# A 16-head attention on one core: scores of two query tiles per block instead of one

### What is the reference?

```python
scale = 1 / sqrt(64)
q = einsum('bsd,hdk->bhsk', x, w_q)      # k and v alike
scores = einsum('bhqk,bhmk->bhqm', q, k) * scale
weights = softmax(scores, axis=-1)
z = einsum('bhqm,bhmk->bhqk', weights, v)
z = transpose(z, (0, 2, 1, 3)).reshape(b, s, h * dk)
return x + einsum('bse,ed->bsd', z, w_o)
```

### What was edited?

In TensorE's step the scores of tiles 0 and 1 are made in one block at its start, and those of tiles 2 and 3 in one block in its middle; the turning, projecting and weighing stand between the blocks in their former order. VectorE and ScalarE get new orders to go with it. ScalarE does the exponentials of a tile ahead of the turned copy and of the projection's copy; VectorE does `split_low` of q after the maximum of tile 1, where it stood ahead of it. GpSimd and the DMA queue are unchanged, and so are all semaphore waits, buffers and instructions; only their order differs.

```diff
--- before.py
+++ after.py
@@ -241,21 +241,23 @@
             last.then_inc(y_ready, 1)
 
         def step(n, u, past, more):
-            for t in range(TILES):
-                scores(n, u, t, past == 0 and t < 2)
-                if t < 2:
-                    if past >= 1:
-                        turn_probs(n - 1, t + 2, False)
-                    if more:
-                        project(n + 1, 1 - u, t)
-                    if t == 1 and past >= 2:
-                        project_out(n - 2)
-                else:
-                    turn_probs(n, t - 2, past == 0 and t == 2)
-                    if past >= 1:
-                        weigh_v(n - 1, 1 - u, t - 2, past == 1)
-                    if t == 3 and more:
-                        project(n + 1, 1 - u, 2)
+            for t in range(2):
+                scores(n, u, t, past == 0)
+            for t in range(2):
+                if past >= 1:
+                    turn_probs(n - 1, t + 2, False)
+                if more:
+                    project(n + 1, 1 - u, t)
+            if past >= 2:
+                project_out(n - 2)
+            for t in range(2, TILES):
+                scores(n, u, t, False)
+            for t in range(2):
+                turn_probs(n, t, past == 0 and t == 0)
+                if past >= 1:
+                    weigh_v(n - 1, 1 - u, t, past == 1)
+            if more:
+                project(n + 1, 1 - u, 2)
 
         for which in range(3):
             project(0, 0, which)
@@ -316,22 +318,29 @@
             nc.vector.tensor_tensor(acc, bank[:, HEADS_OUT, :], acc, ALU.add).then_inc(y_taken, 1)
 
         def step(n, u, past, more):
-            for t in range(TILES):
-                if more and 1 <= t <= 2:
-                    split_low(n + 1, 1 - u, t - 1)
-                row_max(n, t)
-                if t > 0:
-                    reciprocal(n, t - 1)
-                elif past >= 1:
-                    reciprocal(n - 1, TILES - 1)
-                if t >= 2:
-                    take_ptA(n, u, t - 2)
-                elif past >= 1:
-                    take_ptA(n - 1, 1 - u, t + 2)
-                if t == 0 and past >= 2:
-                    take_z(n - 2)
-                if t == 1 and past >= 2:
-                    add_y(n - 2, isinstance(n, int) and n == 2)
+            row_max(n, 0)
+            if past >= 1:
+                reciprocal(n - 1, TILES - 1)
+            if past >= 2:
+                take_z(n - 2)
+            if past >= 1:
+                take_ptA(n - 1, 1 - u, 2)
+            row_max(n, 1)
+            reciprocal(n, 0)
+            if more:
+                split_low(n + 1, 1 - u, 0)
+            if past >= 1:
+                take_ptA(n - 1, 1 - u, 3)
+            if more:
+                split_low(n + 1, 1 - u, 1)
+            reciprocal(n, 1)
+            if past >= 2:
+                add_y(n - 2, isinstance(n, int) and n == 2)
+            row_max(n, 2)
+            take_ptA(n, u, 0)
+            row_max(n, 3)
+            reciprocal(n, 2)
+            take_ptA(n, u, 1)
 
         for which in range(2):
             split_low(0, 0, which)
@@ -385,16 +394,17 @@
             last.then_inc(exp_done, 1)
 
         def step(n, u, past, more):
-            for t in range(TILES):
-                if t >= 2:
-                    take_ptB(n, u, t - 2)
-                elif past >= 1:
+            for t in range(2):
+                exponent(n, t)
+                if past >= 1:
                     take_ptB(n - 1, 1 - u, t + 2)
-                if more and t < 2:
+                if more:
                     take_projection(n + 1, 1 - u, t)
-                exponent(n, t)
-                if more and t == 3:
-                    take_projection(n + 1, 1 - u, 2)
+            for t in range(2):
+                exponent(n, t + 2)
+                take_ptB(n, u, t)
+            if more:
+                take_projection(n + 1, 1 - u, 2)
 
         for which in range(3):
             take_projection(0, 0, which)
```

### What does the profiler show before the change?

One profiled execution on the slowest core, in us unless ns is written; L12 is line 12 of the kernel. 1 busy time (PEld: TensorE's weight loads), 2 busy tenths in 40 slices (PEclk: granted clock), 3 DMA queues, 4 the chain that ended last, 5 costly groups with the idle time before them and its releaser, 6 DMA issues. The chain is left out here.

```text
span 3759.1 us, 81281 instructions
## 1 busy us (share of the span) xinstructions
PE 3364.1 (89%) x26048; PEld 2135.8 (57%) x26048; DVE 2419.6 (64%) x4524; ACT 2243.3 (60%) x6041; POOL 2116.6 (56%) x2856
## 2 busy tenths in 40 slices
PE   7999999999999999999964888888878888888882
PEld 4666666666666666666632555555555555555551
DVE  4666666666666666666664666666656666666755
ACT  5666666666666666666643555665555655655651
POOL 3555555555555555555523666666656666666650
PEclk9999999999999999999987999999999999999996
DMA  3010010010000100100101110111110111110101
GB/s 98 29 34 29 29 34 29 31 33 29 32 31 29 34 29 29 34 29 29 34 5 46 26 25 13 25 25 25 25 32 24 26 25 25 25 24 13 25 20 45
DMA packets 110332, 111.77 MB, mean 30 GB/s; under 512 B 15922, under 2 KB 85084, under 8 KB 108252
## 3 DMA queue, kind: packets, MB, share of 16 engines
q1 hardware_dynamic: 110300, 111.38, 10.8%
HBM read 10.69 MB, written 4.19 MB: 4 GB/s over the span
## 5 line engine op out<-in xcount | busy, mean ns | idle before, releaser
L424 POOL TENSOR_SCALAR probs<-probs,rec 128x512 f32<-128x512 f32 x1024 | 696.8, 693 | 812.1 <-DVE rec L298 812.1
L293 DVE TENSOR_REDUCE negmax<-bank 128x2 f32<-128x1024 f32 x512 | 624.6, 1220 | 559.2 <-PE bank L206 559.2
L383 ACT ACTIVATE probs<-bank,negmax 128x512 f32<-128x512 f32 x1024 | 691.9, 684 | 23.5 <-DVE negmax L293 14.6
L377 ACT ACTIVATE probsT<-bank 128x512 f32<-128x512 f32 x512 | 305.7, 597 | 482.6 <-PE bank L216 482.2
L216 PE MATMUL bank<-ident,probs 128*128 128x128 f32 x4096 | 560.4, 280 | 2.6 <-POOL probs L424 2.0
L216 PEld LDWEIGHTS bank<-ident,probs 128*128 128x128 f32 x4096 | 438.2, 141 | 192.3 <-POOL probs L424 98.0
L206 PE MATMUL bank<-kT,qT 64*128 64x512 f32 x3072 | 499.1, 428 | 0.0
L229 PE MATMUL bank<-probsT,v 128*64 128x512 f32 x2048 | 495.8, 605 | 0.9 <-DVE resid L316 0.9
L1262 POOL TENSOR_TENSOR probs<-probs,rec 128x1024 f32<-128x1024 f32 x128 | 242.8, 1897 | 326.3 <-DVE rec L1119 326.3
L206 PEld LDWEIGHTS bank<-kT,qT 64*128 64x128 f32 x3072 | 256.2, 185 | 200.1 <-issue 150.6
L989 ACT ACTIVATE probs<-bank,negmax 128x128 f32<-128x128 f32 x1024 | 359.3, 381 | 5.8 <-DVE negmax L1113 4.7
(11 more groups left out here) (110 smaller groups left out, 5972.4 us busy)
## 6 DMA issues: line engine op xcount, KB each, us to landing
x_slot<-xT SPq DMA_DIRECT2D x128, 256.0 KB, 2.3
w_slot<-w_all SPq DMA_DIRECT2D x128, 192.0 KB, 2.4
v_mix<-v SPq DMA_DIRECT2D x32, 512.0 KB, 4.5
v_mix<-v SPq DMA_DIRECT2D x32, 384.0 KB, 6.3
x_slot<-work SPq DMA_DIRECT2D x32, 256.0 KB, 5.3
probsT<-in_L_attn_x SPq DMA_DIRECT2D x8, 512.0 KB, 7.3
out<-resid SPq DMA_DIRECT2D x2, 2048.0 KB, 8.7
wqkv_l<-in_L_ffn_wqkv SPq DMA_DIRECT2D x2, 768.0 KB, 6.4
```

What stands on the lines that cost most here:

```text
L293: nc.vector.tensor_reduce(negmax[:, t, :], bank[:, 2 * (t % 2):2 * (t % 2) + 2, :], AX_X, ALU.max, negate=True).then_inc(max_ready, 1)
L377: nc.scalar.activation(probsT[:, u, 1, :, t * P:(t + 1) * P], bank[:, 5, :].rearrange("p (k q) -> p k q", q=P), ACT.Copy).then_inc(ptB_tak ...
L383: last = nc.scalar.activation(probs[:, t, h, :], bank[:, 2 * (t % 2) + h, :], ACT.Exp, bias=negmax[:, t, h:h + 1], accum_out=sums[:, t, h: ...
L424: nc.gpsimd.tensor_scalar(probs[:, t, h, :], probs[:, t, h, :], rec[:, t, h:h + 1], 1.0, ALU.mult, ALU.mult).then_inc(normed, 1)
```

### How long did it take before?

| | |
|---|---|
| time, median of 3 runs | 3760.88 us (3759.45 to 3760.99) |
| profiled execution, span | 3759.1 us |
| busy in the span: TensorE, VectorE, ScalarE, GpSimd | 89%, 64%, 60%, 56% |
| busy from 500 to 1500 us, in the first attention: the same engines | 100.0%, 66.6%, 65.2%, 56.3% |
| mean granted TensorE clock, whole span | 0.976 |

### What did the forecast say?

TensorE was taken as the bound: a chain 1.35 us longer a step, less 0.25 us guessed back from joined blocks, leaves 1.1 us; times 128 is 140 us, giving 3900 us, range 3835 to 3950.

### Did it help?

The kernel now needs 3.1% more time.

The changed kernel takes 3877.85 us (median, 3876.35 to 3879.59) against 3760.93 us in the same session: a ratio of 1.0312, 95% interval 1.0297 to 1.0327, or 116.9 us more. The prediction was 3900 us, slower, with a range of 3835 to 3950.

A forecast was written before the change was run, and what follows sets the result against it.

The forecast's parts named there:

- Bound by TensorE, so holes are paid in full: Where the change acts, TensorE is busy 1000.00 of 1000 us, so any hole the new order leaves there costs full time.
- The chain to the k projection: First to third score block: 5.73 us up to the second projection, plus 1.76 for both projections: 7.49, 1.35 more than before.
- The two exponentials: ScalarE's exponentials of tile 0, a term of the wait ahead of the second projection, put at 1.45 us.
- The turned copy: ScalarE's copy between the exponentials and the q copy, put at 0.60 us, with as much for the q copy.
- VectorE's own chain: Two maxima, two copies and the split in the first half, claimed some 0.3 us shorter and hidden.
- a small hole would do if ScalarE got to the q copy earlier: First half of the step: an earlier q copy would leave only a small hole, but ScalarE's order is fixed.
- What the joined blocks give back: Two score blocks back to back on TensorE may return 0.25 us a step, a guess the rows don't price.
- The other half of the step: The remaining 8.66 us of the 14.80 us step has its inputs in time and stays bound by TensorE.
- The way to the other side: Joined score blocks save TensorE more than the chain costs, 0.4 us a step net: 3710 us; faster given 0.08.

### Why was the prediction right, and where its sizes were off?

**The main cause.** The changed kernel is 116.9 us (3.1%) slower because TensorE, whose record showed no idle time before, runs dry in the first half of each of the 128 steps. It comes 0.25 us later to the turning of tile 3, where it waits for VectorE's copy of tile 2, and another 1.08 us later to the k projection. The k projection may overwrite the bank of the q projection only when VectorE has split off q's low part. The new orders put that split behind the maximum of tile 1, and the q copy that it reads behind the exponentials of tile 0. With the q copy put back ahead of those exponentials (and the turned copy with it) and the split ahead of that maximum, TensorE's joined order unchanged, the kernel took 3809.99 us in the place of 3877.85. The rest of the loss lies in what stands between the joined blocks: with the q projection also put first there, the output projection between the two turnings, and VectorE's copy of z ahead of the first maximum, no wait showed in the first half, and the kernel took 3751.58 us, less than the 3760.68 us of the kernel before. What each of these three is worth by itself was not run.

**Bound by TensorE, so holes are paid in full: right.** The prediction took TensorE to set the pace. It was busy for 1000.00 of 1000 us before and 948.38 after, at the same granted clock (1.00 in both stretches). A step rose from 14.81 to 15.74 us; 128 times 0.93 us is the loss.

**The chain to the k projection: right in mechanism, somewhat too long.** The chain was the maximum of tile 0, its two exponentials, the turned copy and the q copy on ScalarE, the split on VectorE, then the k projection and the output projection. It was put at 7.49 us from the first to the third score block; it measured 7.27. Two terms were too long. The two exponentials were put at 1.45 us, the spacing to the turned copy in the kernel before. The trace of that kernel shows two turnings and their copies in that step:

```profile
1002.59 1.09 PE L216 MATMUL bank<-ident,probs 128*128 128x128 f32 x8
...
1003.72 0.60 ACT L377 ACTIVATE probsT<-bank 128x512 f32<-128x512 f32 x1 [1.32 <-PE bank L216]
...
1005.22 1.09 PE L216 MATMUL bank<-ident,probs 128*128 128x128 f32 x8
...
1006.35 0.60 ACT L377 ACTIVATE probsT<-bank 128x512 f32<-128x512 f32 x1
```

The first copy, marked as waiting for TensorE, starts 1.13 us after its turning; so does the second, which closes the 1.45 us of the prediction. The term thus held a wait for TensorE, by all that the trace shows. Where the turned tile had long been ready, in the changed kernel, the spacing is 1.34 us. The turned copy was put at its whole duration, 0.60 us, but the q copy started 0.47 us after it, as consecutive copies on ScalarE overlap at their ends.

**VectorE's own chain hides behind ScalarE's, some 0.3 us shorter: right in order, too large in size.** This is the chain of two maxima and two copies ahead of the split. It is 0.19 us shorter: with q copied early on ScalarE alone (and VectorE's reciprocal of tile 0 moved behind the split), the split moved from 4.74 to 4.55 us into the step and no further, and the kernel took 3888.57 us. With that reciprocal in its place, as in the changed kernel, the two chains end about 0.1 us apart; this is an estimate, from the 0.07 us that the reciprocal ahead of the z copy takes up to the next start (1015.69 to 1015.76). With the split put early on VectorE alone, ScalarE's list as in the changed kernel, it took 3894.57 us, with VectorE waiting 1.23 us for the copy. The late split is therefore not to be put down to one engine: each holds it almost as long as the other, and undoing one uncovers the other. The prediction's remark that a small hole would do if ScalarE got to the q copy earlier was therefore wrong: that alone gave nothing back.

**What the joined blocks give back: guessed at 0.25 us a step; 0.20 counted.** The guess came near, but had no row behind it. Two joined blocks take 1.60 us in the place of about 1.81, in both halves of the step. But the first pair's 0.22 us came to nothing, because there the chain sets the length, counted from the first block's start. Only the second pair's gain came through, 8.67 to 8.47 us. So the net was 1.13 - 0.20 = 0.93 us a step, not 1.35 - 0.25 = 1.10, and that is the difference between 119 us (117 measured) and 140.

**The other half of the step keeps its inputs in time: right, but with little to spare.** In the changed kernel the trace shows no wait of TensorE there. With the output projection moved ahead of the k projection, the third block came 0.77 us earlier, and 0.38 us of it was lost to a wait for ScalarE's copy of a turned tile; the kernel took 3833.98 us. In the kernel of 3751.58 us, with the waits of the first half closed, the fourth block waited 0.46 us for the exponentials of tile 1.

**The way to the other side, joined blocks that save more than the chain costs, at 3710 us: it did not come about, but its mechanism is real.** With the holes of the first half closed, the joined order beat the kernel before by 9 us. What kept it from more is a price of joining that the prediction did not name: where the third and fourth block stood 3.8 us apart before, the second of a joined pair is wanted about 0.7 us after the first (it started after 1.17 us, 0.46 of them a wait), so its banks must be free that much earlier. Over 128 steps the 0.46 us make 59 us; this is a sum, as no run closed that wait.

### What carries over to other kernels?

When the bound engine's list is regrouped, follow each result that it waits for through the lists of the other engines: a shared bank that is emptied behind a softmax instead of ahead of it stops the bound engine even if every engine has idle time to spare. Where two engines' lists end nearly together at one wait, undo both in one experiment, since either alone shows nothing. Joining like blocks saves a little at each seam, and takes away the work that stood between them and covered the wait for the other engines.

### What did the runs show of the hardware?

Twelve score matmuls in a row hold TensorE's queue for 1.60 us, where two groups of six with other work behind each held it for 0.90 + 0.92 us, at the same durations of one matmul (median 393 ns after, 394 before). The group ahead of a score block is longer too: the q projection took 0.87 us up to a score block and 0.80 up to a turning, the output projection 0.98 and 0.89 (the second figures from the kernel of 3751.58 us). Score matmuls use 64 rows of the array, the turning and the projections all 128 (`64*128` and `128*128` in the rows). The Trainium skill, page "TensorEngine Tiling (Array Packing)", section "Key Properties", says that a change of tiling mode drains the engine. The trace agrees in direction, with 0.20 to 0.24 us saved within a joined pair, which avoids two changes; no run here separates the drain from an overlap of neighbouring score matmuls.

TensorE's busy time understates the hole. In the first half of a step it is 6.46 of 7.27 us, an idle time of 0.81 us, while the starts of the groups come 0.25 + 1.08 = 1.33 us later than before. A group's recorded end runs past the start of the next when nothing waits (a turning is recorded with 1.09 us and the next group starts 0.85 us after it; a q projection with 0.94, and 0.87), so the first 0.1 to 0.2 us of each wait, three in this half, counts as busy. The Trainium skill, page "Perfetto Trace Analysis", section "Tensor Engine Instruction (MATMUL, LD_WEIGHTS)", says that the profiler estimates TensorE's end times rather than observing them; that agrees with these overlapping records. Gaps between starts are the safer measure.
